# Moving the token routing of a two-layer gated cross-attention and MoE kernel by one head pair, splitting its scatters and the last output projection

### Which function is being tuned?

```python
# attention of layer 1, 16 heads of 64; queries from the latents, keys and values from context and latents
q = lat @ Wq
k, v = jnp.split(jnp.concatenate([x, lat], axis=1) @ Wkv, 2, axis=-1)
out = softmax(q k^T * scale) v          # per batch and head
x = x + jnp.tanh(g_xattn[1]) * (out @ Wout)
# feed-forward of layer 1: each token goes to one of 8 experts
xn = _layernorm(x)
logits = jnp.einsum('bld,de->ble', xn, gate_w) + gate_b
probs = jax.nn.softmax(logits, axis=1)  # over the 256 tokens of a batch
idx = jnp.argmax(probs, axis=-1)
for e in range(8):
    h = gelu(xn @ W1[e] + b1[e])
    y = h @ W2[e] + b2[e]
    out = out + jnp.where((idx == e)[..., None], y, 0.0)
x = x + jnp.tanh(g_ffn[1]) * out
```

### What does the change do?

- The routing of batches 0 to 2 comes one head pair earlier at each of its links. For this the last batch's six v tiles use one PSUM bank where they used two, and the transposed probabilities are copied by ACT into SBUF (`prob_tok`).
- Of the six scatters of that set, three are issued in pair 30 and three in pair 31; all six were issued at the start of pair 31.
- The last batch's output projection is issued in two parts: the seven pairs that are divided already ahead of the last pair's `sums1`, the eighth after the first slot tile's hidden layer is turned. The first slots are turned, and their low parts taken, ahead of the last pair's sums and division.
- The links of batch 3's routing come in slot tiles 2 to 6; they came in 3 to 8.

```diff
--- before
+++ after
...
         sm = sb("sm", [P, 4])
+        prob_tok = sb("prob_tok", [P, TQ, ROWS * (B - 1)])
         expert_i = tuple(sb(f"expert_i{z}", [P, 16], I32) for z in range(2))
...
         d_xnD, e_xTD, a_xTD, g_hot = (signal(n) for n in ("d_xnD", "e_xTD", "a_xTD", "g_hot"))
-        e_route, a_route, d_route = signal("e_route", 3), signal("a_route", 2), signal("d_route", 5)
+        e_route, a_route, d_route = signal("e_route", 3), signal("a_route", 3), signal("d_route", 5)
         a_ffnH, d_ffnL = signal("a_ffnH"), signal("d_ffnL")
...
                 return ("wout", b - 1) if p == 0 else ("v", b, 1, 4)
+            if b == B - 1:
+                return None
             if p == 0:
...
                 return 0, 0, 5
+            if b == B - 1 and p <= 4:
+                return b, 1, (0, 1, 2, 3, 5)[p]
             if 1 <= p <= 4:
...
             first_groups = [k for k, g in enumerate(GROUPS) if g[0] < SLOT_TILES[0]]
+            sp.wait_ge(e_st1.sem, e_st1.after(G1 - 2, 0))
             sp.wait_ge(s_scatter[0].sem, 16 * TOKEN_TILES[0])
...
             pool.wait_ge(g_wlow.sem, 4)
-            def scattered(z, of):
+            def scattered(z, of, tiles):
                 pool.wait_ge(s_zero.sem, 32)
                 pool.wait_ge(d_route.sem, d_route.after(z, 4))
-                for t in range(TOKEN_TILES[z]):
+                for t in tiles:
                     pool.indirect_dma_start(
...
                 s = g % 2
-                if g == G1 - 1:
-                    scattered(0, xnA)
+                if g >= G1 - 2:
+                    half = TOKEN_TILES[0] // 2
+                    scattered(0, xnA, range(half * (g - (G1 - 2)), half * (g - (G1 - 2) + 1)))
                 pool.wait_ge(a_exp1.sem, a_exp1.after(g, 2))
...
             spread_hot(0)
-            scattered(1, xnB3)
+            scattered(1, xnB3, range(TOKEN_TILES[1]))
             spread_hot(1)
...
                     w1_high(W1_PAIRS.index(g))
-                if g == G1 - 3:
+                if g == G1 - 4:
                     softmax(0)
...
                     routed(1, xTA[:, 0, :], bank(free_pair(g) + 1)[:, NQ:2 * NQ])
+                if g == G1 - 6:
+                    routed(2, xTA[:, 1:3, :].rearrange("p b q -> p (b q)"), bank(free_pair(g) + 1))
                 if g == G1 - 5:
-                    routed(2, xTA[:, 1:3, :].rearrange("p b q -> p (b q)"), bank(free_pair(g) + 1))
+                    logits_out(0, bank(free_pair(g) + 1))
                 if g == G1 - 4:
-                    logits_out(0, bank(free_pair(g) + 1))
+                    act.wait_ge(e_route.sem, e_route.after(0, 2))
+                    copy(prob_tok[:, :, :], bank(free_pair(g) + 1)[:, 0:NQ]
+                         .rearrange("p (t c) -> p t c", t=TQ)[:, :, 0:ROWS * (B - 1)]).then_inc(a_route.sem, 1)
                 second_high(g, 3)
...
             for tile in range(SLOTS_ALL):
+                if tile == 4:
+                    softmax(1)
                 if tile + 1 < SLOTS_ALL:
                     gelu(tile + 1)
+                if tile == 3:
+                    logits_out(1, bank(7))
                 hidden_high(tile)
...
                     slots_high(TURN_SLOTS.index(tile) + 1)
-                if tile == 3:
+                if tile == 2:
                     routed(3, xTA[:, 0, :], bank(7)[:, 0:NQ])
-                if tile == 4:
-                    logits_out(1, bank(7))
-                if tile == 5:
-                    softmax(1)
             output_part(SLOTS_ALL - 1)
...
                 nt = TOKEN_TILES[z]
-                dve.wait_ge(e_route.sem, e_route.after(z, 2))
+                if z == 0:
+                    dve.wait_ge(a_route.sem, a_route.after(0, 3))
+                    prob = prob_tok[:, :, :]
+                else:
+                    dve.wait_ge(e_route.sem, e_route.after(z, 2))
+                    prob = halves(bank(7)[:, 0:NQ])[:, :, 0:ROWS * nb]
                 own()
-                prob = halves(bank(7)[:, 0:NQ])[:, :, 0:ROWS * nb].rearrange("p t (b k) -> p b t k", b=nb)[:, :, :, 0:E]
+                prob = prob.rearrange("p t (b k) -> p b t k", b=nb)[:, :, :, 0:E]
                 top = top1[:, 0:nt].rearrange("p (b t) -> p b t", b=nb)
...
                         tokens_scale(TQ, 2, False, 2 * TQ)
+                    if p == 4:
+                        largest1(0)
                     if p == 5:
-                        largest1(0)
+                        choices1(0)
                     if p == 6:
-                        choices1(0)
-                    if p == 7:
                         slots1(0)
...
                         tokens_norm(xnA[:, 2 * TQ:3 * TQ, :], x_of(2), 2 * TQ).then_inc(d_xnD.sem, 1)
-                    if p == 5:
+                    if p == 4:
                         probs1(0)
...
                         w2_low(e)
+            slots_low(0)
             divide1(G1 - 1)
-            slots_low(0)
-            residual_c(B - 1)
-            dve.wait_ge(*x_freed(("wout", B - 1)))
-            tokens_stats(range(TQ * (B - 1), TQ * B), 0)
             for tile in range(SLOTS_ALL):
+                if tile == 5:
+                    choices1(1)
                 if tile == 6:
-                    probs1(1)
-                if tile == 7:
-                    choices1(1)
-                if tile == 8:
                     slots1(1)
...
                 hidden_low(tile)
+                if tile >= 1:
+                    output1(tile - 1)
                 if tile == 0:
+                    residual_c(B - 1)
+                    dve.wait_ge(*x_freed(("wout", B - 1)))
+                    tokens_stats(range(TQ * (B - 1), TQ * B), 0)
                     tokens_scale(TQ, 0, False)
                     tokens_scale(TQ, 1, False)
-                if tile >= 1:
-                    output1(tile - 1)
-                if tile in TURN_SLOTS:
-                    slots_low(TURN_SLOTS.index(tile) + 1)
                 if tile == 1:
...
                     tokens_norm(xnB3, x_of(B - 1), 0).then_inc(d_xnD.sem, 1)
+                if tile == 3:
+                    largest1(1)
                 if tile == 4:
-                    largest1(1)
+                    probs1(1)
+                if tile in TURN_SLOTS:
+                    slots_low(TURN_SLOTS.index(tile) + 1)
                 if tile >= SLOTS_ALL - 4 and tile < SLOTS_ALL - 1:
...
                         pe.wait_ge(a_xTD.sem, 1)
+                    if g == G1 - 5:
+                        pe.wait_ge(a_xTD.sem, 2)
                     if g == G1 - 4:
-                        pe.wait_ge(a_xTD.sem, 2)
+                        pe.wait_ge(a_route.sem, a_route.after(0, 1))
                     if g == G1 - 3:
-                        pe.wait_ge(a_route.sem, a_route.after(0, 1))
+                        pe.wait_ge(a_route.sem, a_route.after(0, 3))
                 if n == 1:
...
+            def outputs1_pairs(b, pairs):
+                o = x_ready("wout", b)
+                pe.wait_ge(d_o1.sem, NPAIR * b + pairs[-1] + 1)
+                for p in pairs:
+                    for t in range(TQ):
+                        ins = mm(tok(o, t), o1[:, (NPAIR * b + p) % OS, t * P:(t + 1) * P], wout[:, p, :],
+                                 p == 0 and t == 0, p == NPAIR - 1 and t == TQ - 1)
+                return ins
...
-            def probs1(z):
+            def probs1(z, o):
                 pe.wait_ge(d_route.sem, d_route.after(z, 2))
-                transpose_tiles(bank(7), probT[:, :].rearrange("p (t d) -> p t d", t=TQ), TQ).then_inc(e_route.sem, 1)
+                transpose_tiles(o, probT[:, :].rearrange("p (t d) -> p t d", t=TQ), TQ).then_inc(e_route.sem, 1)
...
                     values1(g - 1, (4, 5))
-                    sums1(g - 1)
+                    if g < G1:
+                        sums1(g - 1)
                 if g < G1:
...
                         turned_in1(1, bank(x_bank(use))[:, NQ:2 * NQ], xnA[:, 0:TQ, :])
+                    if g == G1 - 6:
+                        turned_in1(2, bank(free_pair(g) + 1), xnA[:, TQ:3 * TQ, :])
                     if g == G1 - 5:
-                        turned_in1(2, bank(free_pair(g) + 1), xnA[:, TQ:3 * TQ, :])
+                        logits1(0, bank(free_pair(g) + 1))
                     if g == G1 - 4:
-                        pe.wait_ge(a_xTD.sem, 2)
-                        logits1(0, bank(free_pair(g) + 1))
+                        probs1(0, bank(free_pair(g) + 1))
                     if g + 3 < G1 and g != TURNING_PAIR:
...
                         pe.wait_ge(*x_freed(("proj", G1 - 1, 0)))
-                        probs1(0)
-                    if g == G1 - 2:
                         rank1(0)
...
             expert = list(experts_in(0))
+            pe.wait_ge(d_route.sem, d_route.after(0, 5))
+            outputs1_pairs(B - 1, range(NPAIR - 1))
             slots_turn(0)
+            sums1(G1 - 1)
             up1(0)
-            outputs1(B - 1)
```

(17 more changed lines are left out.)

### Where does the old version spend its time?

How to read it: one execution, slowest core, us unless ns; L and a number is a source line. 1 busy time by engine, 2 the same in 40 slices (tenths; PEclk the granted TensorE clock), 3 DMA queues, 4 the chain that set the end, 5 groups by cost and what they waited for, 6 DMA issues and landing times.

```text
span 724.8 us, 14354 instructions
## 1 busy us (share of the span) xinstructions
PE 656.4 (91%) x5392; PEld 493.3 (68%) x5392; DVE 525.5 (73%) x1074; ACT 374.3 (52%) x580; POOL 353.0 (49%) x450
## 2 busy tenths in 40 slices
PE   5878999999989988999999999999999999839994
PEld 4765666666778776676777767777677776528784
DVE  4667788676598887897766877868897977825533
ACT  3556766665543354545554546545454465315652
POOL 3184444450034422566666666756676566750131
PEclk9879999999999999999999999999999999969998
DMA  8200000000300003000000000102000002020212
GB/s 184 25 0 2 2 2 1 3 2 1 119 1 1 0 1 109 2 1 2 1 16 15 16 2 16 30 2 59 3 2 1 2 1 60 12 58 16 63 44 59
DMA packets 35268, 16.97 MB, mean 23 GB/s; under 512 B 12824, under 2 KB 33648, under 8 KB 35072
## 3 DMA queue, kind: packets, MB, share of 16 engines
q1 hardware_dynamic: 33680, 14.94, 7.9%
q0 software_dynamic: 512, 1.05, 0.5%
q10 hardware_dynamic: 1008, 0.07, 0.1%
HBM read 12.05 MB, written 3.93 MB: 22 GB/s over the span
## 4 chain that ended last, share of the span: by engine, by line
PE 67%; DVE 20%; issue 6%; POOL 3%; DMA 2%; ACT 1%; SPq 0%; POOLq 0%; DVEq 0%; ACTq 0%
PE ps L1919 64%; DVE o L1625 3%; DVE pmax L1612 2%; PE ps L1930 2%; DVE mx L1295 1%; DVE kql L1600 1%; DVE exm L1491 1%; POOL xs_scratch L711 1%; DVE pmax L1609 1%; POOL y_tok L719 1%; DMA raw<-in_L_xattn_Wproj_dram 1%; PE ps L2023 1%; DVE wsel L1488 0%; DMA xs_rawB<-xs_scratch 0%; PE ps L2101 0%
## 5 line engine op out<-in xcount | busy, mean ns | idle before, releaser
L1008 ACT ACTIVATE p<-ps 128x1024 f32<-128x1024 f32 x96 | 96.4, 1025 | 142.8 <-PE ps L1919 142.8
L745 POOL TENSOR_TENSOR acc<-p 128x256 f32<-128x256 f32 x128 | 94.8, 772 | 74.3 <-ACT p L1008 74.1
L1919 PE MATMUL ps<-p,v 128*64 128x256 f32 (+1 forms) x1280 | 123.4, 384 | 2.6 <-DVE o L1626 2.0
L1919 PE MATMUL ps<-kqh 64*128 64x256 f32 (+1 forms) x640 | 110.2, 370 | 11.8 <-DVE pmax L1609 2.9
L751 POOL TENSOR_TENSOR acc<-acc,p 128x256 f32<-128x256 f32 x128 | 90.8, 741 | 55.3 <-ACT p L1008 55.2
L1609 DVE TENSOR_REDUCE pmax<-ps 128x2 f32<-128x1024 f32 x64 | 78.2, 1222 | 34.6 <-PE ps L1919 34.3
L1295 DVE TENSOR_REDUCE mx<-ps 128x1 bf16<-128x512 f32 x128 | 82.5, 687 | 26.5 <-PE ps L1919 25.9
L1919 PEld LDWEIGHTS ps<-p,v 128*64 128x64 f32 (+1 forms) x1280 | 66.1, 126 | 48.5 <-issue 15.3
L1919 PEld LDWEIGHTS ps<-kqh 64*128 64x128 f32 x640 | 61.8, 191 | 41.0 <-issue 34.0
L648 POOL TENSOR_SCALAR q<-qst,rmask 128x256 fp32r<-128x256 f32 x64 | 58.7, 934 | 59.4 <-ACT qst L768 59.4
L872 ACT ACTIVATE p<-ps 128x1024 f32<-128x1024 f32 x64 | 65.5, 1026 | 23.0 <-PE ps L1919 21.3
(11 more groups left out here) (315 smaller groups left out, 1437.5 us busy)
## 6 DMA issues: line engine op xcount, KB each, us to landing
w_raw<-in_L_ffn_W_dram SPq DMA_DIRECT2D x8, 256.0 KB, 2.7
ys_scratch<-y SPq DMA_DIRECT2D x22, 64.0 KB, 1.5
ctx_all<-in_ctx_dram SPq DMA_DIRECT2D x4, 256.0 KB, 5.9
raw_kv<-in_L_xattn_Wkv_dram SPq DMA_DIRECT2D x1, 1024.0 KB, 4.9
ctx_all<-in_L_ffn_W_dram SPq DMA_DIRECT2D x4, 256.0 KB, 3.7
w_raw_late<-in_L_ffn_W_dram SPq DMA_DIRECT2D x4, 256.0 KB, 3.8
xs_scratch<-xnA SPq DMA_DIRECT2D x1, 832.0 KB, 4.5
xs_rawA<-xs_scratch SPq DMA_DIRECT2D x3, 256.0 KB, 3.2
```

Of the source, the lines that this page charges most:

```text
L745: ins = pool.tensor_tensor(acc1[:, at], p1[:, s, 0, at], p1[:, s, 1, at], ALU.add)
L1008: act.activation(p1[:, g % 2, u, :], bank(2 * (n % 2), 2), ACT.Exp, scale=SCALE1).then_inc(a_exp1.sem, 1)
L1919: return pe.matmul(o, lhsT, rhs, start=start, stop=stop)
```

### What were the times without the change?

| | before |
|---|---|
| time, median of 3 | 726.36 us (726.35 to 726.59) |
| the profiled execution's own time | 726.61 us |
| its span in the trace | 724.8 us |
| mean granted clock of PE | 0.975 |
| PE busy | 656.4 us (91%) |
| DVE busy | 525.5 us (73%) |
| ACT busy | 374.3 us (52%) |
| POOL busy | 353.0 us (49%) |
| 636 to 642 us: PE, DVE, ACT, POOL busy | 0.00, 0.00, 0.00, 5.83 us; PE clock 0.67 |
| 642 to 648 us: PE, DVE, ACT, POOL busy | 2.20, 2.78, 1.61, 3.56 us; PE clock 0.50 |
| 684 to 696 us: PE, DVE, ACT, POOL busy | 10.45, 4.32, 6.06, 0.15 us; PE clock 1.00 |

### Faster or slower?

About level: a run takes 0.43% less time than it did.

| | before | changed |
|---|---|---|
| time, median | 726.24 us (723.74 to 726.59, 6 runs) | 722.61 us (721.19 to 723.37, 6 runs) |
| ratio, 95% interval | | 0.9957 (0.9943 to 0.9971) |
| the profiled execution's own time, span | 726.61, 724.8 us | 721.19, 719.4 us |
| PE, DVE, POOL busy | 656.4, 525.5, 353.0 us | 655.2, 529.6, 354.7 us |

What follows compares the result with a forecast made beforehand. The bound was taken to be the hand-over from the last head pair to the slot tiles, where PE waits for POOL's last fold. Terms: -11 - 1.5 + 3 - 1.5 = -11 us, giving 715.4 us, between 711.5 and 719.5.

Steps and rivals of the forecast that it cites:

- PE idles 9.4 us before the last fold, and POOL's scatters are the reason: Hand-over from last head pair to slot tiles: PE idle 9.4 us, as POOL issues six scatters before adding and folding.
- POOL reaches the last fold 3.7 us earlier: POOL, pairs 30 and 31: three scatters (4.0 us) moved to pair 30 bring the last fold 3.7 us earlier, near 640.0 us.
- pair 30's own fold slips by 2 us at no cost: POOL in pair 30: its fold may come some 2 us later, since PE has slack behind it.
- 28 matmuls of the output projection leave the path, 4.0 us: PE at the hand-over: 28 of 32 projection matmuls, 4.0 of 4.53 us, leave the path behind the first slot tile.
- The slots arrive earlier and are turned and split while PE waits, 3.2 us: From the last fold's end to the first slot tile: about 3.2 of 4.4 us go.
- The gain lasts to the end: Behind the second slot tile: PE bounds nearly every tile, so the hand-over's gain of some 11 us lasts.
- the waits of the routing in adjacent tiles cost 2.5 us beyond those of before: Batch 3's routing in slot tiles 2 to 6: less slack between links, 2.5 us of added waits.
- The late norm: Batch 3's routing in the slot tiles: DVE's norm comes about 2 us late for PE's transposes.
- The softmax: Batch 3's routing in the slot tiles: softmax with its 1.28 us table load and the one back to gelu, waited for at once.
- A wait of 1.5 us ahead of tile 13 goes: Ahead of slot tile 13: batch 3's slots land before they are needed, removing a wait of about 1.5 us.
- PE's clock behind a shorter hole gives back 1.5 us: PE behind the hand-over: a higher granted clock after the shorter hole, estimated at -1.5 us.
- 0.5 us for the routing links in pairs 26 to 30: Head pairs 26 to 30: the routing links placed there cost 0.5 us.

### Why was the prediction right and wrong?

The way was right, the size was not: 715.4 us was forecast, between 711.5 and 719.5, and 722.61 us was measured, against 726.24 before. The main cause of so small a gain is the routing of the last batch in adjacent slot tiles, above all one DVE step. Traces set to the same fold (that of head pair 29, just ahead of the change) show the hand-over from attention to the slot tiles 8.6 us shorter at slot tile 1 and 7.1 us at tile 2; at the end 2.6 us of this are left. With one DVE step moved, the scaling of the probabilities in slot tile 4 ahead of the low part of the hidden layer, the kernel ended 3.45 us earlier in the aligned traces (717.15 us by the median of four executions, 716.0 to 720.14). With the whole routing of the last batch back in tiles 3 to 8, and all else as changed, it ended 3.5 us earlier (718.59 us). The second cause is nearly as large: POOL's last fold was to end 3.7 us earlier and ended 0.3 us earlier.

- *PE idles 9.4 us before the last fold, and POOL's scatters are the reason.* Right of the kernel before: POOL was busy with six scatters, the adds and the fold all through that wait. The wait fell to 3.1 us, but not because the fold came sooner: work of PE itself, 28 matmuls of the output projection and the turning of the first slots, now fills it.
- *POOL reaches the last fold 3.7 us earlier, as three of six scatters leave pair 31, and pair 30's own fold slips by 2 us at no cost.* This step failed, and it is the larger miss of the hand-over. The last fold ended 0.3 us earlier. From pair 30's fold to the adds of pair 31 the gain was 5.7 us, more than the 4.0 us foreseen, as POOL no longer waits there for the slots (1.39 us before). But pair 30's fold slipped by 3.4 us and not by 2, and as POOL had no slack behind it, all of this came off. Then the last four adds took 4.39 us instead of 2.76, and the fold 1.59 instead of 1.26, which the prediction had at nothing: 5.7 - 3.4 - 2.0 leaves 0.3 us. Of the 3.4 us, 1.85 come with the routing moved into pair 30, as the kernel with all six scatters ahead of pair 31, and so none ahead of pair 30's adds, shows. In the trace the small steps for the slots and experts take DVE 3.6 us (613.64 to 617.25 us; 4.3 us in the kernel with six scatters, so this share may be up to 0.7 us less in the changed one), in front of the row maxima of pair 31 that PE needs; a pair later, where they stood before, no further pair's maxima follow. No run moved these steps alone. The rest is the scatters' wait for the slots (2.35 us idle) and their issue. The slow adds had come to run beside DVE's subtractions; with six scatters ahead of pair 31 the subtractions ran beside the scatters, and the adds took 2.77 us.
- *28 matmuls of the output projection leave the path, 4.0 us.* Right, and a little more: tile 0 to tile 1 takes 1.52 us where it took 6.15. With the projection in one piece the kernel took 725.57 us, and in the aligned traces 4.75 us more than the changed one, so nearly all of the gain that remained hangs on this part.
- *The slots arrive earlier and are turned and split while PE waits, 3.2 us.* Right: from the end of the last fold to tile 0 it is 0.8 us where it was 4.4.
- *The gain lasts to the end, as PE bounds nearly every tile, and the waits of the routing in adjacent tiles cost 2.5 us beyond those of before.* This is the step that failed by most. The term was mis-sized: tiles 1 to 8 cost 6.8 us more, 1.4 of them between tiles 1 and 2, and from tile 2 to the end it is 4.5 us, 3.45 of them by one DVE step. The late norm was foreseen with 2 us and took PE 0.6 us. The softmax was foreseen as a table load of 1.28 us and the one back to gelu, waited for at once. What was not read was DVE's order: behind the sums it had the low part of tile 4's hidden layer, which ACT reached only after the table load back, a gelu and a copy. PE waited 3.65 us in one piece, and the stretch from tile 5 to tile 6 took 6.40 us where it had taken 3.08. With the DVE step moved PE's wait was 0.46 us and the stretch 3.20 us.
- *A wait of 1.5 us ahead of tile 13 goes.* Wrong: it is 1.50 us in both kernels. It is not a wait for late slots, but the copy and the split that follow the turning, one tile ahead of their use.
- *PE's clock behind a shorter hole gives back 1.5 us.* Wrong: from the start of tile 0 the granted clock was 0.64 for 1.52 us and 0.79 for the next 5.63 us; in the kernel before it was 0.71 for 6.15 us and then 1.00. By an estimate from these figures the changed kernel lost 1.7 us there and the kernel before 1.8, so next to nothing was given back. Behind the new wait the clock fell again, to 0.76 for tiles 6 and 7, which took 7.01 us against 6.51 at a clock of 1.00 in the kernel with the DVE step moved.
- *0.5 us for the routing links in pairs 26 to 30.* The folds of pairs 24 to 29 keep their distance within 0.02 us, so pairs 26 to 29 cost nothing; pair 30 cost about the 1.85 us above.

The Trainium skill bears on two of these. "SBUF — State Buffer", section "SBUF: two separate sides", says that DVE and GpSimd (POOL here) arbitrate for one pair of ports, that an operation of each with SBUF inputs (for DVE, two of them) holds it for the whole instruction, and that the other blocks. This case's traces agree: DVE's subtraction of two SBUF operands took 0.68 us beside scatters, 1.21 us beside POOL's adds, and 3.52 us in one case where four adds of 2.77 us in all ran beside it. That the ports are the cause is what the page says; the runs show only what ran beside what. "ScalarE: Activation LUTs", section "What ACT_TABLE_LOAD costs", has about 1283 ns for a load and about 2.66 us with a drain for each switch. The load agrees (1.28 us), but no such drain shows here: the load starts 0.02 us after the instruction ahead of it ends, and the next activation 0.02 us after the load, so a switch cost 1.3 us, and it is this figure that counts for this kernel.

### What carries over to other kernels?

Before work is moved earlier on an engine that works in order, read what stands next to its new place: a link that waits for another engine costs not its own time but all that this engine has ahead of the answer. Moving half of a block of work to an earlier slot of the same engine helps only as far as that engine was idle there; if both slots are full, only the order changes. And a chain of short links through four engines needs a place for each where the one before it has had time to finish: the way from slot tile 12 to 13, where the last batch's slots are first used, took 4.79 us before, 4.55 us with the links two tiles earlier and 4.88 us with them put back, so the shorter chain was worth 0.3 us, and one DVE step in the wrong place cost 3.45 us by the aligned traces. Work that is moved on one engine can also come to lie beside other work on another: POOL's last adds and fold, beside DVE's subtractions, took 2.0 us more.

### What did the runs show of the hardware?

Two engines that both add or subtract large SBUF tiles slowed each other down here: POOL's four adds of 128x256 went from 2.76 to 4.39 us and DVE's subtractions of 128x512 from 0.68 to 1.21 us, while the issue of indirect DMAs by POOL left DVE's at 0.68. A wait of PE of 3.65 us was followed by a granted clock of 0.76 over the next 7 us, one of 0.46 us by a clock of 1.00. In two other kernels with the same wait of 3.65 us the next two slot tiles had a granted clock of 0.79 and 0.67.
